# Binary convolution and wavelet block on one core: PReLU output laid out by image and channel, f32 fusion and projection as 64x64 tiles, both images of a pair in one step

## The diff under test

- PReLU writes into `xin` itself, which has five slots instead of two; `zed` and the positive pass of ScalarE are gone, and PReLU is x + (1 - a) * relu(-x - k).
- Fusion writes its outputs with partitions (image, channel) and one PSUM bank for each half of the rows. It does this by four 64x64 matmuls per tap: the input's row half gives the rows of the array, the image gives the columns. Projection goes back from (image, channel) to (row half, channel) in the same manner.
- What lies between (eviction, transposes, reductions over channels, spatial and channel map) is one instruction for both images where it was two; the channel map scales the projection's weights (`wps`) instead of `spa`.
- All four banks of `lb` are used; the small results share them.
- GpSimd makes the first stage of the inverse wavelet for both images, and adds the identity of all pairs but the last. bias2 is added in the second stage by VectorE.
- Each engine's order of steps is new, and the loop over the middle pairs is unrolled.

```diff
-BAND_FREES = {3: 1, 4: 3, 6: 5, 7: 6}
-SIGNS_AT = {0: 3, 1: 6}
-WRAP_AT = {0: 5, 1: 7}
-PACK_AT = {0: 5, 1: 8}
+SLOTS = 5
+PROJ_BANK = (0, 0, 2, 0)
+SIGNS_AT = {0: 3}
+PACK_AT = {0: 5}
+NEAR, FAR = 0, 2
+SMALL = 400
...
-        xin = sb("xin", [P, 2, 2, HP])
-        zed = sb("zed", [P, 2, 2, HP])
+        xin = sb("xin", [P, SLOTS, 2, HP])
...
+        wf = sb("wf", [P, 4, C])
+        wp = sb("wp", [P, NB, C])
+        wps = sb("wps", [P, NB, C])
...
+        lb = ctx.enter_context(nc.psum_tensor("lb", [P, 4, 512], F32))
+        ps_sp = lb[0:QJ, FAR, SMALL:SMALL + 2 * NG]
+        ps_hid = lb[0:2 * HID, NEAR, SMALL:SMALL + 2]
+        ps_ch = lb[:, NEAR, SMALL + 8:SMALL + 9]
...
+        def both(bank):
+            return lb[:, bank:bank + 2, 0:Q]
...
+                if live(p - 3):
+                    for im in ORDER:
+                        store(p - 3, im)
+                        if live(p + 2):
+                            load(p + 2, im)
+            for p in range(PAIRS + 3):
+                period(p, p % 2)
...
-            def first_stage(l, i, k):
+            def first_stage(l, j, k):
                 if k == 0:
-                    pool.wait_ge(s_band, 8 * l + 4 * i + 4)
-                    if not first(l):
-                        pool.wait_ge(s_fly, 4 * l - 2 + 2 * i)
-                nc.gpsimd.tensor_tensor(half[:, i, k, :, :], band[:, i, 0::2, :], band[:, i, 1::2, :],
+                    pool.wait_ge(s_band, 4 * l + 2 * j + 2)
+                    if j == 0 and l:
+                        pool.wait_ge(s_fly, 4 * l)
+                rows = "p i (r w) -> p i r w"
+                to = half[:, :, j, :].rearrange("p i (r a w) -> p i r a w", a=2, w=W2)[:, :, :, k, :]
+                nc.gpsimd.tensor_tensor(to, band[:, :, 2 * j, :].rearrange(rows, w=W2),
+                                        band[:, :, 2 * j + 1, :].rearrange(rows, w=W2),
...
+            def add_identity(l, i):
+                im = ORDER[i]
+                pool.wait_ge(s_fly, 4 * l + 2 * i + 2)
+                nc.gpsimd.tensor_tensor(res[:, im, :], res[:, im, :], xin[:, l % SLOTS, im, :], ALU.add).then_inc(s_out, 1)
+            for p in range(PAIRS + 3):
+                if live(p - 3) and p - 3 < PAIRS - 1:
+                    add_identity(p - 3, 0)
+                    add_identity(p - 3, 1)
+                if live(p - 2):
+                    for j in range(2):
+                        for k in range(2):
+                            first_stage(p - 2, j, k)
...
+            def bands(l, *some):
                 for b in some:
...
+                    if b in (0, 2) and l:
+                        act.wait_ge(s_half, 4 * (l - 1) + b + 2)
+                    act.wait_ge(s_proj, 4 * l + b + 1)
+                    nc.scalar.activation(band[:, :, b, :], both(PROJ_BANK[b]), ACT.Relu,
                                          bias=bias2[:, b:b + 1], scale=inv2[:, b:b + 1]).then_inc(s_band, 1)
...
+            def fuse(m):
+                act.wait_ge(s_F, m + 1)
+                if m:
+                    act.wait_ge(s_T, m)
+                nc.scalar.activation(fused[:, :, :], both(FAR), ACT.Relu,
                                      bias=bias1[:, 0:1], scale=inv1[:, 0:1]).then_inc(s_fu, 1)
...
-            def positive(m, mp, i):
-                im = ORDER[i]
-                if not (isinstance(m, int) and m < 2) and not last(m):
-                    act.wait_ge(s_out, 2 * (m - 2) + i + 1)
-                nc.scalar.activation(prelu_of(m, mp, im), xin[:, mp, im, :], ACT.Relu,
-                                     bias=kbias[:, 0:1]).then_inc(s_pos, 1)
...
+            def channel_sums(l):
+                act.wait_ge(s_back, l + 1)
+                if l:
+                    act.wait_ge(s_proj, 4 * l)
+                nc.scalar.activation(spa[:, :, :], both(NEAR), ACT.Copy, accum_out=chst[:, 0:1]).then_inc(s_spa, 1)
...
+                act.wait_ge(s_cm, l + 1)
+                nc.scalar.activation(chmap[:, :], ps_ch, ACT.Sigmoid).then_inc(s_cmap, 1)
+                act.wait_ge(s_cmap, l + 1)
+                nc.scalar.activation(wps[:, :, :], wp[:, :, :], ACT.Copy, scale=chmap[:, 0:1]).then_inc(s_wps, 1)
...
+            def prelu(m, i):
+                dve.wait_ge(s_neg, 2 * m + i + 1)
+                x = xin[:, m % SLOTS, ORDER[i], :]
+                nc.vector.scalar_tensor_tensor(out=x, in0=neg[:, :], scalar=calpha[:, 0:1], in1=x,
+                                               op0=ALU.mult, op1=ALU.add).then_inc(s_z, 1)
...
+                    dve.wait_ge(s_sp, m)
+                dve.wait_ge(s_Ts, m + 1)
+                for c in range(2):
+                    nc.vector.tensor_reduce(spin[:, c, :, :].rearrange("p i g -> p g i"),
+                                            spt[:, :, :].rearrange("p g (i c) -> p g i c", c=C),
+                                            AX.X, (ALU.add, ALU.max)[c]).then_inc((s_sum, s_mx)[c], 1)
...
+            def second_stage(l, i):
                 im = ORDER[i]
...
+                dve.wait_ge(s_half, 4 * l + 4)
+                if l:
                     dve.wait_ge(s_st[im], 32 * l)
                 for dx, op in enumerate((ALU.add, ALU.subtract)):
...
+                    nc.vector.scalar_tensor_tensor(out=res[:, im, :].rearrange("p (q b) -> p q b", b=2)[:, :, dx],
+                                                   in0=half[:, im, 0, :], scalar=obias[:, 0:1], in1=half[:, im, 1, :],
+                                                   op0=ALU.add, op1=op).then_inc(s_fly, 1)
...
                     if n >= 3 and conv:
...
+                        add_a(p, n - 3)
                     elif n < 3 and mid:
...
+                        add_a(m, n + STEPS - 3)
                     if mid and n == 0:
...
+                        add_b(m, VAR - 1)
+                    if late and n == 1:
                         channel_maxima(l)
...
+                    if mid and n == 2:
+                        prelu(m, 0)
+                    if mid and n == 4:
+                        prelu(m, 1)
+                    if conv and n == 5:
+                        add_b(p, 0)
+                    if live(p - 3) and n == 6:
+                        second_stage(p - 3, 0)
+                        if p - 3 == PAIRS - 1:
+                            add_identity(p - 3, 0)
+                    if prep and n == PACK_AT.get(p, 7):
+                        weigh(p + 1)
+                        pack(p + 1, 1 - p % 2)
+                    if live(p - 3) and n == 8:
                         second_stage(p - 3, 1)
...
+                        if p - 3 == PAIRS - 1:
+                            add_identity(p - 3, 1)
                     if conv and n == 9:
...
+                        add_b(p, 1)
                     if mid and n == 9:
...
+                        over_channels(m)
+                    if mid and n == 11:
                         weight_pixels(m)
...
+            def back(l):
+                pe.wait_ge(s_spt, l + 1)
+                if l:
+                    pe.wait_ge(s_band, 4 * l)
+                for f in range(2):
+                    for j in range(NJ):
+                        one = nc.tensor.transpose(lb[:, NEAR + f, j * QJ:(j + 1) * QJ], spt[:, f * NJ + j, :],
+                                                   ident[0:QJ, 0:QJ])
+                one.then_inc(s_back, 1)
...
+            def fusion(m):
+                pe.wait_ge(s_z, 2 * m + 2)
+                if m == 0:
+                    pe.wait_ge(s_ready, 1)
+                else:
+                    pe.wait_ge(s_sig, m)
                 for tap in range(4):
-                    one = nc.tensor.matmul(lb[:, FUSION_BANK[i], 0:Q].rearrange("p (r w) -> p r w", w=W2), wf[:, tap, :],
-                                            zsub(m, mp, ORDER[i], tap // 2, tap % 2), start=(tap == 0), stop=(tap == 3))
+                    for im in range(2):
+                        for f in range(2):
+                            src = zsub(m, im, tap // 2, tap % 2)
+                            one = nc.tensor.matmul(lb[im * C:(im + 1) * C, FAR + f, 0:Q].rearrange("p (r w) -> p r w", w=W2),
+                                                   wf[f * C:(f + 1) * C, tap, :], src[f * C:(f + 1) * C],
+                                                   start=(tap == 0), stop=(tap == 3))
...
+            def project(l, b):
+                if b == 0:
+                    pe.wait_ge(s_wps, l + 1)
+                elif b == 2 and live(l + 1):
+                    pe.wait_ge(s_Ts, l + 2)
+                elif b != 2:
+                    pe.wait_ge(s_band, 4 * l + (b + 1) // 2)
+                for im in range(2):
+                    for f in range(2):
+                        one = nc.tensor.matmul(lb[f * C:(f + 1) * C, PROJ_BANK[b] + im, 0:Q], wps[im * C:(im + 1) * C, b, :],
+                                               spa[im * C:(im + 1) * C, f, :], start=True, stop=True)
+                one.then_inc(s_proj, 1)
...
```

(70 more changed lines are left out.)

471 lines of the change are left out of this document (124 added, 347 removed).

## The program it belongs to

```python
# x is (32, 64, 56, 56) f32
out = sign(x + bias0)
out1 = conv3x3(out, scale0 * sign(w0))
out2 = conv3x3(shift4(out, 1), scale1 * sign(w1))
out3 = conv3x3(shift4(out, 3), scale2 * sign(w2))   # shift4: rolls quarters of the channels
s = bn(out1 + out2 + out3) + x + bias1
x = where(s > 0, s, a * s) + bias2                  # PReLU; also the identity below

wav = concat(haar_dwt(x))                           # (32, 256, 28, 28)
fused = relu(bn1(conv1x1(wav, fusion_w, fusion_b))) # 256 -> 64 channels
sp_map = conv7x7(concat(mean_c(fused), max_c(fused)))
spatial_out = sigmoid(sp_map) * fused
ch_map = sigmoid(mlp(mean_hw(spatial_out)) + mlp(max_hw(spatial_out)))
projected = relu(bn2(conv1x1(ch_map * spatial_out, proj_w, proj_b)))  # 64 -> 256
return haar_idwt(projected) + x
```

## The kernel as it stood

| | value |
|---|---|
| median of the runs | 639.79 us |
| profiled execution: its time, its span | 643.8 us, 642.0 us |
| TensorE matmul busy | 538.9 us (84%) |
| VectorE busy | 526.8 us (82%) |
| ScalarE busy | 418.4 us (65%) |
| GpSimd busy | 153.9 us (24%) |
| mean granted TensorE clock | 0.932 |
| DMA queue q1, share of 16 engines' span | 69.8% |

### Profiler output for the unedited kernel

The page is one execution under the profiler, slowest core; times in us unless marked ns, Lnnn a source line. Parts: engine busy times, 40 slices in busy tenths (PEclk is TensorE's granted clock), DMA queues, the critical chain, the costliest instruction groups (busy, mean ns, idle before and its releaser), DMA issues. The chain is left out here.

```text
span 642.0 us, 11982 instructions
## 1 busy us (share of the span) xinstructions
PE 538.9 (84%) x4168; PEld 299.2 (47%) x4168; DVE 526.8 (82%) x605; ACT 418.4 (65%) x678; POOL 153.9 (24%) x78
## 2 busy tenths in 40 slices
PE   0478789899988879898989899898989898896860
PEld 0234445555554545454545544554545545454430
DVE  2456677798998977799898998987998989879576
ACT  5335667576777657585867777675858677666540
POOL 3000003222131333212132333332122333332231
PEclk9979889798999979798999999997989999898966
DMA  8986764795877767695877878686858778642244
GB/s 231 188 143 105 162 102 98 120 216 117 182 165 152 193 106 194 119 198 121 171 182 140 203 114 208 113 227 113 194 132 163 182 129 210 102 116 51 51 101 100
DMA packets 82564, 94.90 MB, mean 148 GB/s; under 512 B 66434, under 2 KB 66822, under 8 KB 82536
## 3 DMA queue, kind: packets, MB, share of 16 engines
q1 hardware_dynamic: 82536, 94.53, 69.8%
HBM read 27.98 MB, written 25.69 MB: 84 GB/s over the span
## 5 line engine op out<-in xcount | busy, mean ns | idle before, releaser
L833 PE MATMUL cv<-planes,wl 128*64 128x392 f16 x2304 | 236.8, 350 | 60.0 <-DMA planes<-planes 37.9
L387 POOL TENSOR_TENSOR half<-band 128x784 f32<-128x784 f32 x62 | 148.8, 2421 | 474.7 <-ACT band L429 474.7
L833 PEld LDWEIGHTS cv<-planes,wl 128*64 128x64 f16 x2304 | 123.2, 113 | 170.0 <-issue 63.8
L676 DVE SCALAR_TENSOR_TENSOR xin<-cv,scale,xin 128x392 f32<-128x392 f32 x192 | 117.4, 620 | 76.1 <-PE cv L841 75.4
L494 ACT ACTIVATE qb<-cv 128x392 f16<-128x392 f32 x192 | 92.6, 493 | 66.0 <-PE cv L833 65.9
L896 PE MATMUL lb<-spa,wp 128*128 128x392 f32 x256 | 111.0, 533 | 2.5 <-ACT spa L522 1.4
L685 DVE SCALAR_TENSOR_TENSOR xin<-qb,bscale,xin 128x1568 f32<-128x1568 f16 x48 | 106.0, 2209 | 0.5 <-ACT qb L494 0.5
L429 ACT ACTIVATE band<-lb,bias,inv 128x392 f32<-128x392 f32 x128 | 84.9, 678 | 24.9 <-PE lb L896 24.8
L857 PE MATMUL lb<-zed,wf 128*128 128x392 f32 x240 | 93.8, 534 | 0.0
L410 ACT ACTIVATE sgn<-xin,pr 128x1568 f16<-128x1568 f32 x32 | 51.2, 1600 | 28.6 <-DMA xin<-in_x 23.3
L857 PEld LDWEIGHTS lb<-zed,wf 128*128 128x128 f32 x240 | 47.8, 201 | 37.0 <-issue 32.3
(11 more groups left out here) (86 smaller groups left out, 344.1 us busy)
## 6 DMA issues: line engine op xcount, KB each, us to landing
xin<-in_x SPq DMA_DIRECT2D x64, 392.0 KB, 6.4
out<-res SPq DMA_DIRECT2D x64, 392.0 KB, 4.7
planes<-pk SPq DMA_DIRECT2D x64, 210.0 KB, 3.6
planes<-planes SPq DMA_DIRECT2D x32, 420.0 KB, 4.8
planes<-wrap SPq DMA_DIRECT2D x128, 49.0 KB, 3.7
planes<-planes SPq DMA_DIRECT2D x32, 103.1 KB, 3.0
planes<-planes SPq DMA_DIRECT2D x32, 99.4 KB, 4.1
zed<-in_wnat SPq DMA_DIRECT2D x1, 864.0 KB, 9.5
```

Source lines behind the costliest of these rows:

```text
L387: nc.gpsimd.tensor_tensor(half[:, i, k, :, :], band[:, i, 0::2, :], band[:, i, 1::2, :], (ALU.add, ALU.subtract)[k]).then_inc(s_half, 1)
L676: nc.vector.scalar_tensor_tensor(out=tile_rows(xin, pp, 0, t), in0=cv[:, n % RING, 0:TN], scalar=scale[:, v:v + 1], in1=tile_rows(xin, pp, ...
L833: one = nc.tensor.matmul(cv[f * C:(f + 1) * C, bank, 0:TN].rearrange("p (r w) -> p r w", w=W), wl[:, v, k, :], pl[:, row:row + TR, col:col ...
```

## Forecast, written ahead of the run

VectorE was taken to bound a pair: 28.8 us plus 2.8 of waits makes 31.6, 3.3 less than now, or 50 us over 15 periods, so about 589; head and drain roughly cancel. Predicted 588 us, range 560 to 620.

## On the chip

Change in run time: +9.3%.

The changed kernel takes 698.89 us (median of 4, 696.69 to 700.67) against 640.52 us for the kernel before (median of 4, 637.37 to 645.88): 1.093 times as long, 95% interval 1.088 to 1.098. The profiled execution spans 698.9 us. The forecast was 588 us; the change made the kernel slower by 58 us.

What follows compares the result with a forecast made beforehand.

Steps and rivals of the forecast that it cites:

- 2.8 us of waits: Waits in one pair's period, kept at 2.8 us on top of VectorE's 28.8, from some 3 us before.
- roughly cancel: Head and drain around the sixteen pair periods: their changes were taken to offset each other, with no size given.
- Four 64x64 tiles at once halve the f32 work: TensorE's fusion (5.9 us a pair) and projection (6.7): both halve if four 64x64 tiles run at once.
- 6.3 us less a pair, 26.0 us of TensorE left: TensorE's work per pair falls from about 32.3 us to 26.0 through halved fusion and projection.
- VectorE falls by 3.1 us a pair, to 28.8: VectorE, from 31.9 us: additions moved and small steps saved leave 27.3, with 1.5 given back to GpSimd's slowing.
- 1.5 us a pair had been set aside: VectorE beside GpSimd: f16 additions of 1568 elements slow down (3.12 us against 1.84), estimated 1.5 us a pair.
- GpSimd works about 21 us a pair: GpSimd takes on as much again as its 5.22 us for one image's additions, about 21 us a pair.
- ScalarE is no limit: ScalarE, at 25.7 us a pair before, loses a positive pass per image and does not bound the period.
- DMA stays at 26.9 us a pair and becomes dense: DMA engines' work per pair is unchanged at 26.9 us and becomes dense in the shorter period.
- the merged images make the waits coarser: Fusion waits for both PReLUs, later projections for two-image evictions; waits still kept at 2.8 us a pair.
- The rival in the prediction: Row-half tiles do not overlap, TensorE stays at 32.3 us, period about 36.5, near 665 us; slower given 0.11.

## Review

### Why the prediction was wrong

The prediction (588 us, 560 to 620, faster with 0.83) took a pair's period as the busiest engine's work plus 2.8 us of waits, 31.6 us in place of 34.9. Measured: 698.89 us against 640.52, 1.093 times as long.

**Main cause.** A ring through the DMA queue set the changed kernel's period for a pair of images. It runs: load of x; its sign on ScalarE; what stands in ScalarE's fixed order between sign and "wrapped copy", the copy from which the queue makes the column shifts; then the column and row shifts; then the next loads in the same queue. By the timelines a turn took 39.7 us in the middle of the changed run, where the same pieces took 35.5 us before. The loads now have a store between them (4.6 us to 7.5 from the first load to the end of the last one's issue). From the second sign to the wrapped copy it was 3.3 us before and 6.3 after, as the signs were put ahead of evictions: TensorE waits for the eviction and then projects and convolves at a granted clock of 0.50, and ScalarE waits for that. ScalarE waited 76.8 us in all for x (23.3 before).

Three runs bear this out, the first most. With stores and loads put ahead of the planes of the shift by three, all transfers kept, the kernel took 663.33 us instead of 698.89 and ScalarE waited 5.4 us for x. Its mean period between the first plane copies of pairs 2 and 15 fell from 38.7 to 35.6 us; that of the kernel before was 36.0. With the loads left where they were and only the second sign behind an eviction it took 675.3 us; that also spared TensorE most of its wait for evictions. Without the loads behind the first five pairs, which also spares a fifth of the bytes, it took 655.64. So the late load cost 36 of the 58 us by the first run, and all of the 35 us lost between pair 2 and pair 15.

**The rest of the loss** is in the head (up to pair 2's first plane copy, 13.2 us longer) and the drain (behind pair 15's, 8.8 us longer), where the prediction had said that they roughly cancel. The cause in the head was read from the traces and not tried: eight loads for pairs 2 and 3 stand in front of pair 1's planes, and the convolution waits for them. First the queue, then TensorE, of the changed kernel:

```profile
41.19 5.05 SPq L241 DMA_DIRECT2D xin<-in_x  x8
46.28 0.59 SPq L250 DMA_DIRECT2D planes<-pk  x1
```

```profile
64.81 2.17 PE L749 MATMUL cv<-planes,wl 128*64 128x392 f16 x12 [15.62 <-DMA planes<-pk]
```

In the drain VectorE, with nothing else left, waits for GpSimd's first stage of the wavelet of the last pair, both images in one piece:

```profile
685.89 1.98 DVE L677 SCALAR_TENSOR_TENSOR res<-half,obias 128x784 f32<-128x784 f32 x2 [10.78 <-POOL half L356]
```

GpSimd began that piece 3.3 us after its input was there, as it still added pair 14's identity. But the identity additions are not what makes this wait: with loads early and the additions cut to 8 columns it was still 10.57 us. They cost elsewhere in the drain, which fell from 112.8 us to 102.6 by that cut (one run of it); four calls of the second stage that stood beside them took 3.87 us instead of 7.1.

**Why no gain in the middle either.** The prediction's steps, one by one, each in short and then what was measured:

- Four 64x64 tiles at once halve the f32 work. Right. Fusion of two images took 3.05 us against 2.97 for one, and fusion with projection 120 us against 213 over the run, 5.8 us less a pair where 6.3 was forecast. The Trainium skill's page "TensorEngine Tiling (Array Packing)", section Overview, has 64x64 as four independent tiles; these rows agree with that.
- 6.3 us less a pair, 26.0 us of TensorE left. Wrong in its end. Only 45 us came off TensorE's busy time in the run, 2.8 a pair (33.7 to 30.9, busy time over 16), since it waited more and then ran at 1.2 GHz: a convolution tile took 2.17 us behind a wait of 4.50 us, in a stretch with a granted clock of 0.50, and 1.21 us in a dense stretch at 1.00. The untouched convolution and correcting matmuls grew by 40 us.
- VectorE falls by 3.1 us a pair, to 28.8. It fell by 2.3 (526.8 to 489.8 us over 16, 32.9 to 30.6). The slowing by GpSimd fell elsewhere than forecast. The f16 additions, for which 1.5 us a pair had been set aside, took 106.5 us in all against 106.0. Weighting the pixels of a pair rose from 1.4 us to 2.6, since GpSimd's first stage now stood beside it; the second stage, which now also adds bias2, rose from 61.1 us in all to 70.2. The sum did not decide the time. With loads early and GpSimd's identity additions cut to 8 columns, the f16 additions fell from 2.50 to 1.84 us each, VectorE lost 63 us of work in them and the sign scaling, and the time moved 2.5 us; between pair 2 and pair 15 the period was 36.3 us instead of 35.6. The weighting was not freed in that run, so whether its delay costs time stays open. The Trainium skill's page "SBUF — State Buffer", section "SBUF: two separate sides", tells of one port pair that VectorE and GpSimd lock against each other for a whole instruction. The traces agree for the scaling of the signs: in all 12 pairs of the changed kernel in which it stood beside a GpSimd addition it ended 0.42 or 0.43 us after that addition did (one scaling ran from 345.13 to 347.37 us, the addition beside it from 343.43 to 346.94), and alone it took 0.56 us.
- GpSimd works about 21 us a pair. It was 14.5 (232.0 us over 16); the identity addition took 3.56 us, and the first stage 7.6 us a pair. This did not matter to the sum.
- ScalarE is no limit. Right by its work, which fell from 418.4 to 336.3 us, and wrong by its order, since it is the joint of the ring.
- DMA stays at 26.9 us a pair and becomes dense. The work stayed (69.8% of 642.0 us and 63.7% of 698.9 us are 448 and 445 us), but it did not become dense. What counted of the DMA was its order, which the prediction did not look at, though the queue's new step is in the diff.
- 2.8 us of waits a pair. This is the step that failed. The mean period was 38.7 us where TensorE, the busiest, worked 30.9 and VectorE 30.6, so waits were about 8. The 2.8 was about the distance between the 34.9 us of one pair of the kernel before (the mean of pairs 2 to 15 was 36.0) and its two busiest engines (32.3 and 31.9), carried over. The prediction itself had said that the merged images make the waits coarser, and gave that no price; TensorE's waits for ScalarE's evictions ahead of its projections rose from about 1 us in all to 75. But the distance belongs to no engine: here it came from a ring across the fixed orders of engines and queue. By the pieces of its trace the kernel before had this ring all but tight, 35.5 us a turn with ScalarE waiting for x 17 times. If so, taking work off TensorE and VectorE could not have shortened the period by itself; a run with the ring alone shortened in that kernel was not made. Taking the load out of its ring did not bring 31.6 either: in the kernel without later loads the period was 35.4 us; with the loads ahead of the shift-by-three planes 35.6; with the reductions also put ahead of an f16 addition 36.0, and there the chain of waits ran through the queue, ScalarE's copies and one convolution tile, 35.5 us from wrapped copy to wrapped copy in the turn looked at.
- The rival in the prediction, 665 us because tiles in different row halves do not overlap, was wrong in its reason; a slower kernel came by another way.

**What stays open.** Which ring sets the 35 to 36 us that remain was not settled. Placing TensorE's later projections, transposes back and spatial matmuls one step later, with the loads early, made 716.52 us from 663.33, since VectorE then stood 73.0 us for the sigmoid and the convolution 94.1 us behind VectorE. Exchanging the reductions and the addition on VectorE left 663.92 us. That four different orders all came to 35.4 to 36.3 us suggests several rings of nearly the same length, so that shortening one uncovers the next; this was not shown.

### What to carry to other kernels

When every engine and the DMA queue runs a fixed order, find the rings before you sum busy times: for each load, follow what it feeds round to its own next issue, add up the pieces, and look whether someone waits at the joint. More buffers (five slots for two here) bought nothing while the load that fills them was still issued last: ScalarE's wait for x went from 23.3 us to 76.8. In a diff that rewrites the order of issue, price the moved lines first and the saved work second, and look at head and drain by themselves.

### What the runs showed of the hardware that I had not expected

- GpSimd beside VectorE: the scaling of 1568 f16 signs took 0.56 us on average with the identity additions cut, and 2.50 us with them; the addition of 1568 from f16 took up to 4.80 us, against 1.84 alone. The offset at the end is constant, as if VectorE stood still until GpSimd was done: the scaling ended 0.42 or 0.43 us after the GpSimd instruction beside it in 12 pairs of the changed kernel, and in 13 of the kernel before, where that instruction was the first stage. The weighting of 1024 pixels ended 1.08 or 1.09 us after GpSimd's first stage in 14 of 16 pairs, and took 1.23 us alone.
- f32 64x64 tiles: 32 records in 3.05 us for what would be 16 records of 128x128 in about 5.9 (two times 2.97), both in stretches at a granted clock of 1.00.
- TensorE's clock: a stretch of 2 us behind a wait of 4.50 us had a granted clock of 0.50 and a dense one 1.00; a tile of 12 matmuls took 2.17 and 1.21 us.
